# A two-layer language-model tower on one core: first block shared by GpSimd and VectorE, class rows moved into the second attention, banded attention's loads reordered and its sums taken in 32-dim halves

## The chip, the cores and the metric

One core of a Trainium2 chip runs the whole program. The metric is the device time of one execution in microseconds; the time before is the median of three executions. The engines are TensorE (PE in the rows; its weight loads are PEld), VectorE (DVE), ScalarE (ACT), GpSimd (POOL) and SyncE (SP), which here only issues DMAs.

## What is computed

4096 token ids (16 sequences of 256) pass through an embedding and four residual blocks, all in float32, 256 wide:

```
h = take(table, ids)                                   # (16, 256, 256)
h = h + attn0(LN(h))     # causal attention, 16 heads of 16, rotary scaling, l2-normed q and k
h = h + ffn0(LN(h))      # attention, 16 heads of 16; sim(q, guide) per token, scaled by the
                         # sequence's min and max: class = sim > 0.9; tokens attend in their class
h = h + attn1(LN(h))     # banded attention, 16 heads of 64, window 64:
                         #   softmax(q k^T / 8 + band) v, then @ wo + bo
h = h + moe(rmsnorm(LN(h)))   # 8 experts, top 2
```

## The kernel before

The residual stream `hres` stays in SBUF (128 tokens x 32 tiles x 256). The program is a row of blocks; a block ends when all its engines have reached its end, and the engines' order inside a block is written out by hand, with semaphores between them. A loop runs over the 16 sequences ("batches") as a software pipeline: in iteration i, batch c = i is at its scores and sums, b = i+1 at its projections (and maxima), later ones at layer norm.

- Setup block (L251 to L327). VectorE writes constants (memsets), among them the zero rows 96 to 127 of `kst` and `qst` (L286, L288); then it waits for all weight loads and builds the rotated weights. SyncE waits for two memsets and then issues the loads. GpSimd does nothing.
- `attention0(W, 0)` is attn0, `attention0(W, 1)` is ffn0. `gather(j)` (L1308) fetches the two embedding tiles of batch j by indirect DMAs of GpSimd. Its first work is the layer-norm statistics of batch 0 on VectorE (L485).
- `classes(W)` (L1351 to L1390) is a block between the two: three transposes on TensorE, some 16 small instructions on VectorE, which make the class rows `mrow`. ffn0 reads them in the DMAs of `stack(j)` (L883, L885).
- `attention1(W)` is attn1. Its SyncE loads wq, wk, wv and then "rest" (wo, bq, bk, bv, bo); ScalarE, GpSimd and VectorE wait for all of the rest (L1580, L1684 and in the loop). `constants()` builds the band masks on VectorE. Per batch TensorE does scores (L1799, L1808), q, k and v projections (L1712, L1750), row maxima (L1766, L1777), `weighted(c)` (L1829) and `projected` (L1838).
- `weighted(j, c)` handles two heads (c is 0 to 7): `prob` times v gives 64 dims per head, so two heads fill the 128 output partitions of one PSUM tile; `prob` times `ones1` gives each head's sum on the same 64 partitions. psD and psE take turns. ScalarE turns the sums into inverses (`inverse_sums`: Ln at L235, Exp at L236), VectorE multiplies (`scaled`, L1524).

```
for col, ones in ((0, False), (S, True)):       # L1822
    for kb in range(TT):
        for half in range(2):                   # a float32 matmul is two PE instructions
```

Of the kernel before, what the change touches and what calls it, by code (L numbers as in the profile page):

```python
# [16 lines left out]
P = 128  # L17
# [123 lines left out]
def build(nc, a, out):  # L141
    with ExitStack() as ctx:
# [107 lines left out]
        passed = sem("passed")  # L250
        with nc.Block() as blk:  # L251

            wloads = [
                (cst[:, :], a["consts"]),
                (W["wqkv0"][:, :, :], a["w_qkv0"].rearrange("(c p) n -> p c n", p=P)),
# [4 lines left out]
            ]  # L260
            for wo, src in (("wo0", "w_out0"), ("wo1", "w_out1")):
                for j in range(4):
                    wloads.append((W[wo][32 * j:32 * j + D, :, :],
                                   a[src].rearrange("(g j d) n -> j d g n", g=G4, j=4)[j]))

            @blk.sync
            def _(sp):
                sp.dma_start(idx[:, :], a["ids"]).then_inc(idx_in, 16)
                sp.wait_ge(built, 2)
                for dst, src in wloads:  # L270
                    sp.dma_start(dst, src).then_inc(loaded, 16)
                sp.wait_ge(built, 3 + NGEN)
                for par in range(NGEN):
                    sp.dma_start(W["kst"][par][MAX_ROW:MAX_ROW + 3, :, :],
                                 W["part"][0][0:3 * H, 0, 0, :]).then_inc(rows_in, 16)
                sp.wait_ge(rows_in, 16 * NGEN)
                sp.wait_ge(loaded, 16 * len(wloads))
                sp.wait_ge(idx_in, 16)

            @blk.vector  # L280
            def _(v):
# [3 lines left out]
                for par in range(NGEN):  # L285
                    nc.vector.memset(W["kst"][par][96:128, :, :], 0.0).then_inc(built, 1)  # L286
                for par in range(NGEN):
                    nc.vector.memset(W["qst"][par][96:128, :, :], 0.0).then_inc(built, 1)  # L288
# [9 lines left out]
                v.wait_ge(loaded, 16 * len(wloads))  # L298
                v.wait_ge(built, 10 + 2 * NGEN + NV)
                nc.vector.memset(W["half"][0:REG, :], 0.5).then_inc(built, 1)  # L300
                nc.vector.tensor_copy(identb[:, :], ident).then_inc(built, 1)
# [5 lines left out]
                n = 14 + 2 * NGEN + NV  # L307
# [50 lines left out]
        first_signals = {}  # L358
        first_stacks = []
        hT_all = nc.dram_tensor("hT_all", (B, P, DC, S), F32, kind="Internal").ap()  # L360

        def attention0(W, kind):
# [7 lines left out]
            table = a["table"]  # L370
# [28 lines left out]
            def signal(name, per):  # L399

                if name in first_signals:
                    before = first_signals[name]
                    return Signal(before.sem, per, before.at(B, 0))
# [42 lines left out]
            if kind:  # L446
# [4 lines left out]
                x_rows = sem("f_x_rows")  # L451
            if kind == 0:
# [24 lines left out]
            with nc.Block() as blk:  # L477
                @blk.vector
                def _(v):
# [120 lines left out]

                    for i in range(-4, B + 2):
# [259 lines left out]
                def _(sp):  # L861
# [7 lines left out]
                    def stack(j):  # L869
# [10 lines left out]
                        if kind:  # L880
                            mrow = W["mrow"][j:j + 1, :, :]
# [38 lines left out]
                def _(pe):  # L920
# [283 lines left out]

                    def iteration1(i):
                        c, b, a, f = i, i + 1, i + 3, i - 1
                        if live(b):
# [95 lines left out]
                def _(pool):  # L1303
                    def gather(j):
                        if j >= 4:
                            pool.wait_ge(gathered[j % 4], 16 * TT * (j // 4))
                        for t in range(j * TT, (j + 1) * TT):
                            pool.indirect_dma_start(hres[:, t, :], None, table,  # L1308
                                                    bass.IndirectOffsetOnAxis(ap=idx[:, t:t + 1].bitcast(U32), axis=0)
                                                    ).then_inc(gathered[j % 4], 16)  # L1310

# [20 lines left out]
                    if kind == 0:  # L1332
                        for j in range(3):
                            gather(j)
                    for i in range(-4, B):
                        if kind == 0 and 3 <= i + 7 < B:
                            gather(i + 7)
# [6 lines left out]
        def classes(W):  # L1344


            simT, mm, lim, inv = W["simT"], W["mm"], W["lim"], W["inv"]
            step = sem("s_step")
            turned = sem("s_turned")
            with nc.Block() as blk:  # L1350
                @blk.tensor  # L1351
                def _(pe):
                    for t in range(TT):
                        last = nc.tensor.transpose(psD[0:B, t * P:(t + 1) * P],
                                                   W["simc"][:, :].rearrange("p (b t) -> p t b", t=TT)[:, t, :], ident)
                    last.then_inc(turned, 1)
                    pe.wait_ge(step, 3)
                    nc.tensor.transpose(psE[0:2, 0:B], mm[:, :], ident[0:B, 0:B]).then_inc(turned, 1)
                    pe.wait_ge(step, 5)
                    nc.tensor.transpose(psD[0:B, 0:2], lim[:, 1:1 + B], ident[0:2, 0:2]).then_inc(turned, 1)  # L1360

                @blk.vector
                def _(v):
                    v.wait_ge(turned, 1)
                    nc.vector.tensor_copy(simT[:, :], psD[0:B, 0:S]).then_inc(step, 1)
                    v.wait_ge(step, 1)
                    nc.vector.tensor_reduce(mm[:, 0:1], simT[:, REG:S], AX.X, ALU.min, negate=True).then_inc(step, 1)
                    nc.vector.tensor_reduce(mm[:, 1:2], simT[:, REG:S], AX.X, ALU.max).then_inc(step, 1)
                    v.wait_ge(turned, 2)
                    nc.vector.tensor_reduce(lim[:, 0:1], psE[0:2, 0:B], AX.X, ALU.max).then_inc(step, 1)  # L1370
                    v.wait_ge(step, 4)
                    nc.vector.tensor_copy(lim[:, 1:1 + B], lim[:, 0:1].to_broadcast([2, B])).then_inc(step, 1)
                    v.wait_ge(turned, 3)
                    nc.vector.tensor_copy(inv[:, 0:2], psD[0:B, 0:2]).then_inc(step, 1)
                    v.wait_ge(step, 6)
                    nc.vector.tensor_tensor(inv[:, 2:3], inv[:, 1:2], inv[:, 0:1], ALU.add).then_inc(step, 1)
                    v.wait_ge(step, 7)
                    nc.vector.reciprocal(inv[:, 3:4], inv[:, 2:3]).then_inc(step, 1)
                    v.wait_ge(step, 8)
                    nc.vector.tensor_scalar(simT[:, :], simT[:, :], inv[:, 0:1], inv[:, 3:4], ALU.add, ALU.mult).then_inc(step, 1)  # L1380
                    v.wait_ge(step, 9)
                    nc.vector.tensor_scalar(W["crow"][:, :], simT[:, :], 0.9, None, ALU.is_gt).then_inc(step, 1)
                    v.wait_ge(step, 10)
                    nc.vector.memset(W["crow"][:, 0:REG], 1.0).then_inc(step, 1)
                    v.wait_ge(step, 11)
                    for r, (m_, a_) in ((0, (-1.0, 1.0)), (2, (NEG, 0.0)), (3, (-NEG, NEG))):
# [1114 lines left out]
```

## Time and profile before

| | |
|---|---|
| median of 3 executions | 2287.36 us (2282.68 to 2287.71) |
| profiled execution | 2286.46 us, span of its trace 2284.7 us |
| PE, DVE, ACT, POOL busy | 2005.7, 1154.4, 862.7, 636.2 us |
| setup block, to the first work of attn0 | 0 to 29 us |
| attn0 | 29 to 538.7 us |
| classes block | 538.7 to 544.4 us |
| ffn0 | 544.4 to 983.6 us |
| attn1 | 983.6 to 1876 us, of it 812 us from the first to the last batch's scores |
| moe | 1876 us to the end |

A stage in which one engine is busy all the time is worth what that engine's instructions cost; a stage in which all wait is worth what the waited-for thing costs. Busy shares over the whole program say neither.

### The profile page before, as it was taken

To read this page: it belongs to the slowest core of one execution; us is meant where nothing else is said; L and a number is where in the kernel's file an instruction comes from. 1 tells how busy PE (TensorE), PEld (TensorE's weight loads), DVE (VectorE), ACT (ScalarE), POOL (GpSimd) and SP (SyncE) were. 2 spreads that over 40 slices of the span, in tenths; PEclk is the share of its full clock that TensorE was granted. 3 is DMA by queue.
4 is the path that set the end of the run, shared out by engine and by line. 5 is a ranking of instruction groups with operands and counts; after the bars stand their busy time and mean duration, and the time that the engine had idled before them with its cause. 6 is when DMAs were issued, how large, how long until landed. Compare 5 with 4: busy or idle time off the path is not lost. (4 is left out here: it accounts for less than half of the span.)

```text
span 2284.7 us, 43390 instructions
## 1 busy us (share of the span) xinstructions
PE 2005.7 (88%) x17527; PEld 1440.8 (63%) x17527; DVE 1154.4 (51%) x2449; ACT 862.7 (38%) x1711; POOL 636.2 (28%) x610
## 2 busy tenths in 40 slices
PE   2799999985799999759999999999999977399991
PEld 1578888864566666446777777777777756255551
DVE  5466666641667767433232233322323237677776
ACT  1366666641355555413233333333233222032330
POOL 2433333301323233002222222222222220155551
PEclk9899999987899999879999999999999995599995
DMA  3755555512856657020000000000000015022226
GB/s 81 97 73 79 76 71 72 73 27 45 103 72 87 81 77 79 6 86 1 1 1 2 1 2 1 2 1 2 2 1 1 2 38 207 14 70 77 79 77 235
DMA packets 128830, 120.01 MB, mean 53 GB/s; under 512 B 14249, under 2 KB 119225, under 8 KB 128377
## 3 DMA queue, kind: packets, MB, share of 16 engines
q1 hardware_dynamic: 120281, 94.42, 24.8%
q0 software_dynamic: 8352, 22.82, 3.8%
q8 instruction: 142, 2.33, 0.5%
q14 instruction: 55, 0.45, 0.1%
HBM read 43.57 MB, written 21.89 MB: 29 GB/s over the span
## 5 line engine op out<-in xcount | busy, mean ns | idle before, releaser
L1678 POOL TENSOR_SCALAR_AFFINE_SELECT prob<-prob 128x768 f32<-128x768 f32 (+1 forms) x128 | 94.9, 742 | 647.9 <-ACT prob L1608 647.9
L1712 PE MATMUL psC<-hT,w 128*128 128x256 f32 x1024 | 256.2, 395 | 0.8 <-ACT hT L1590 0.8
L1712 PEld LDWEIGHTS psC<-hT,w 128*128 128x128 f32 x1024 | 186.8, 192 | 42.6 <-issue 21.7
L1496 DVE TENSOR_TENSOR kT<-psC,bk 128x512 f32<-128x512 f32 x64 | 44.3, 692 | 227.1 <-PE psC L1712 227.1
L775 ACT ACTIVATE prob<-psC 128x1024 f32<-128x1024 f32 x128 | 130.5, 1020 | 55.9 <-PE psC L1042 50.9
L2278 PE MATMUL psA<-w_up,xT 128*128 x284 | 140.0, 616 | 1.4 <-ACT xT L2321 1.4
L549 DVE TENSOR_REDUCE nmax<-psA 128x4 f32<-128x1024 f32 (+1 forms) x96 | 116.8, 1217 | 32.7 <-PE psA L1011 19.6
L549 DVE TENSOR_REDUCE nmax<-psB 128x4 f32<-128x1024 f32 x96 | 116.9, 1217 | 27.0 <-PE psB L1008 17.4
L1321 POOL CAST part<-qk 128x1024 bf16<-128x1024 f32 x32 | 33.2, 1036 | 334.7 <-ACT qk L749 318.7
L1750 PE MATMUL psC<-w,hT 128*128 128x512 f32 x256 | 122.7, 612 | 0.0
L1838 PE MATMUL psC<-wo,ot 128*128 128x256 f32 x512 | 114.8, 382 | 1.4 <-DVE ot L1524 1.4
L2242 POOL DMA_INDIRECT xb<-flat_rows,tok x71 | 68.9, 970 | 148.7 <-POOLq L2116 123.8
L1838 PEld LDWEIGHTS psC<-wo,ot 128*128 128x128 f32 x512 | 96.1, 190 | 15.4 <-DVE ot L1524 1.6
L1316 POOL TENSOR_TENSOR qk<-qk,qkn 128x1024 f32<-128x1024 f32 x16 | 37.9, 2366 | 239.3 <-ACT qkn L236 239.3
L1008 PE MATMUL psA<-kst,qst 98*128 98x256 bf16 (+1 forms) x448 | 71.0, 266 | 33.9 <-DMA qst<-qkn 13.3
L1608 ACT ACTIVATE prob<-psA 128x768 f32<-128x768 f32 x64 | 51.9, 810 | 122.4 <-PE psA L1808 120.7
L1681 POOL TENSOR_SCALAR_AFFINE_SELECT prob<-prob 128x768 f32<-128x768 f32 (+1 forms) x128 | 94.8, 741 | 8.8
L2248 POOL DMA_INDIRECT y_rows<-yb,dst x71 | 70.1, 987 | 91.3 <-DVE yb L2376 88.0
L1042 PE MATMUL psC<-qst,kst 101*128 101x256 bf16 x512 | 84.5, 277 | 4.7 <-ACT prob L775 3.9
L2327 ACT ACTIVATE sg<-gl 128x256 f32<-128x256 f32 x71 | 29.6, 416 | 156.0 <-DVE gl L2357 156.0
L2296 PE MATMUL psC<-w_down,aT 128*128 x284 | 80.8, 407 | 6.9 <-ACT aT L2333 4.3
L235 ACT ACTIVATE logs<-psD 128x256 f32<-128x256 f32 x64 | 24.5, 383 | 153.1 <-PE psD L1829 153.1
(326 smaller groups left out, 4607.4 us busy)
## 6 DMA issues: line engine op xcount, KB each, us to landing
qst<-part SPq DMA_DIRECT2D x192, 128.0 KB
kst<-part SPq DMA_DIRECT2D x192, 128.0 KB
yk<-y_rows SPq DMA_DIRECT2D x16, 512.0 KB, 6.8
hT_all<-hT SPq DMA_DIRECT2D x16, 256.0 KB, 2.5
hT<-hT_all SPq DMA_DIRECT2D x16, 256.0 KB, 3.2
w_up<-in_mlp_w SPq DMA_DIRECT2D x8, 512.0 KB, 7.3
flat_rows<-z SPq DMA_DIRECT2D x8, 512.0 KB, 4.0
out_h<-hres SPq DMA_DIRECT2D x8, 512.0 KB, 5.1
```

The costliest lines, as they stand in the source:

```text
L549: nc.vector.tensor_reduce(nmax[:, t, h0:h0 + nh], buf_max[n][:, :].rearrange("p (j k) -> p j k", j=nh), AX.X, ALU.max, negate=True).then_i ...
L775: nc.scalar.activation(prob[:, kb, h0:h0 + nh, q0:S], buf_score[n][:, :].rearrange("p (j q) -> p j q", j=nh), ACT.Exp).then_inc(exp_done.s ...
L1008: last = nc.tensor.matmul(buf[:, m * nk:(m + 1) * nk], qst[0:MAX_ROW, h0 + m, t * P:(t + 1) * P], kst[0:MAX_ROW, h0 + m, 0:nk], start=True ...
L1042: last = nc.tensor.matmul(buf[:, m * nq:(m + 1) * nq], kst[0:STACK, h0 + m, kb * P:(kb + 1) * P], qst[0:STACK, h0 + m, q0:S], start=True, ...
L1678: nc.gpsimd.affine_select(tile, tile, pattern=[[0, 4], [1, nq]], compare_op=ALU.is_ge, fill=zero, base=0, channel_multiplier=-1).then_inc( ...
L1681: nc.gpsimd.affine_select(tile, tile, pattern=[[0, 4], [-1, nq]], compare_op=ALU.is_ge, fill=zero, base=WIN - 1, channel_multiplier=1).the ...
L1712: last = nc.tensor.matmul(bank[which][:, x * S:(x + 1) * S], w[:, which, d, c * P:(c + 1) * P], hT[:, d, at:at + S], start=(d == 0), stop= ...
L1750: last = nc.tensor.matmul(bank[u % 2], hT[:, d, at:at + P], w[:, 2, d, half * 512:(half + 1) * 512], start=(d == 0), stop=(d == DC - 1))
L1838: last = nc.tensor.matmul(bank[0][:, t * E:(t + 1) * E], ot[:, c, t * P:(t + 1) * P], W["wo"][:, c, :], start=(c == 0), stop=(c == C1 - 1))
L2248: pool.indirect_dma_start(yrows, bass.IndirectOffsetOnAxis(ap=W["dst"][:, s:s + 1].bitcast(U32), axis=0), yb[s % NYW][:, :], None).then_in ...
L2278: last = nc.tensor.matmul(psU[s % 2], xT[s % 2][:, c * P:(c + 1) * P], w_up[:, c, bass.ds(e, 1), :].rearrange("p a f -> p (a f)"), start=( ...
L2296: last = nc.tensor.matmul(psY[s % 2], aT[s % 2][:, f * P:(f + 1) * P], w_down[:, f, bass.ds(e, 1), :].rearrange("p a n -> p (a n)"), start ...
```

## The change

1. Setup. SyncE issues the constants and qkv weights at once and no longer waits for memsets before them; only the w_out loads still wait for their memsets. GpSimd issues `gather(0)` here and does the six memsets of `kst` and `qst`. VectorE waits only for the first two loads (`first_in`).
2. The classes block is gone. Its three TensorE steps stand at the head of ffn0's iterations -4, -3 and -2 (`classes_turned`), its VectorE part ahead of VectorE's loop, both in psE; SyncE waits for them just before the class-row DMAs of a batch (`step`, 16).
3. attn1's loads are issued as wq, bq, bk, bv, bo, wk, wv, wo. ScalarE waits for the biases only at the first `queries`, TensorE for wo at the first `projected`. VectorE normalises batch 0 before `constants()`.
4. `weighted(j, g)` handles four heads (g is 0 to 3), each on 32 output partitions, in three passes: v dims 0 to 31, v dims 32 to 63 (both in psD), sums (a half of psE, halves in turn). `inverse_sums` and `scaled` run four times in place of eight, `scaled` over 2 x 256 columns. `wo` has its rows permuted on the host to match. psD has no double any more: `weighted(g)` waits for `scaled(g-1)`. Semaphores of ffn0 are reused in attn1.

```diff
+            def _(pool):
+                pool.wait_ge(idx_in, 16)
+                gather(pool, 0)
+                for par in range(NGEN):
+                    nc.gpsimd.memset(W["kst"][par][96:128, :, :], 0.0).then_inc(pooled, 1)
+                for par in range(NGEN):
+                    nc.gpsimd.memset(W["qst"][par][96:128, :, :], 0.0).then_inc(pooled, 1)
...
-                for par in range(NGEN):
-                    nc.vector.memset(W["kst"][par][96:128, :, :], 0.0).then_inc(built, 1)
...
-                v.wait_ge(loaded, 16 * len(wloads))
+                v.wait_ge(first_in, 16 * len(first))
...
                         if kind:
+                            sp.wait_ge(step, n_step)
                             mrow = W["mrow"][j:j + 1, :, :]
...
+                        if i < -1:
+                            classes_turned(i + 4)
...
+                    sp.dma_start(*loads[0]).then_inc(loaded, 16)
                     for dst, src in rest:
                         sp.dma_start(dst, src).then_inc(loaded_rest, 16)
+                    sp.dma_start(*loads[1]).then_inc(loaded_k, 16)
+                    sp.dma_start(*loads[2]).then_inc(loaded_v, 16)
+                    sp.dma_start(W["wo"][:, :, :], ...).then_inc(loaded_o, 16)
...
-                    act.wait_ge(loaded_rest, 16 * len(rest))
...
+                        if j == 0 and u == 0:
+                            act.wait_ge(loaded_rest, 16 * len(rest))
...
+                    def weighted(j, g):
+                        pe.wait_ge(banded.sem, banded.at(j, 2 * g + 2))
+                        if g:
+                            pe.wait_ge(head_out.sem, head_out.at(j, g))
...
+                        for x in range(3):
+                            o = sums_of[g % 2] if x == 2 else psD[:, x * S:(x + 1) * S]
                             for kb in range(TT):
+                                for m in range(4):
+                                    h, position = 4 * g + m, 4 * g + 2 * (m % 2) + m // 2
+                                    q0, nq, d0 = kb * P, (QS, P)[kb], h * D1 + x * D1 // 2
+                                    left = W["ones1"][:, 0:D1 // 2] if x == 2 else v1[j % 2][:, kb, d0:d0 + D1 // 2]
+                                    last = nc.tensor.matmul(o[32 * m:32 * m + 32, q0:q0 + nq], left, prob[:, kb, position, 0:nq],
+                                                            start=(kb == 0), stop=(kb == 1), skip_group_check=True)
```

GpSimd's rows from the start of the setup block into attn0, before (the shape stands at the end of a row, partitions first):

```order
5 L1302 UNCONDITIONAL_BRANCH
6 L1308 DMA hres<-in_table,idx 128x256 x12
7 L1316 ISA
```

VectorE's memsets of the setup block before, in the same notation:

```order
1 L282 MEMSET only 128x1024
2 L283 MEMSET wo 128x1024
3 L284 MEMSET part 128x1024
4 L286 MEMSET kst 32x2048 x3
5 L288 MEMSET qst 32x2112 x3
6 L290 MEMSET vaug 128x1024 x4
```

GpSimd's rows of the same stretch now:

```order
5 L296 UNCONDITIONAL_BRANCH
6 L258 DMA hres<-in_table,idx 128x256 x2
7 L301 MEMSET kst 32x4096 x3
8 L303 MEMSET qst 32x4224 x3
9 L262 UNCONDITIONAL_BRANCH
10 L1377 UNCONDITIONAL_BRANCH
11 L258 DMA hres<-in_table,idx 128x256 x10
```

Two gathers and six memsets moved to GpSimd's setup block. VectorE wrote the bf16 rows as 2048 and 2112 32-bit words; GpSimd's instructions have 4096 and 4224 elements.

TensorE in attn1, four heads of `weighted` before, between projections (L1712):

```order
3843 L1712 MATMUL psC<-hT,w 128x256 x4
3844 L1829 MATMUL psD<-prob,v_1 64x192 x2
3845 L1829 MATMUL psD<-prob,v_1 64x128 x2
3846 L1829 MATMUL psD<-prob,ones 64x192 x2
3847 L1829 MATMUL psD<-prob,ones 64x128 x2
3848 L1712 MATMUL psC<-hT,w 128x256 x4
3849 L1829 MATMUL psE<-prob,v_1 64x192 x2
3850 L1829 MATMUL psE<-prob,v_1 64x128 x2
3851 L1829 MATMUL psE<-prob,ones 64x192 x2
3852 L1829 MATMUL psE<-prob,ones 64x128 x2
```

The same four heads now (L1731 is the projection, L1848 `weighted`):

```order
3745 L1731 MATMUL psC<-hT,w 128x256 x4
3746 L1848 MATMUL psD<-prob,v_0 32x192 x4
3747 L1848 MATMUL psD<-prob,v_0 32x128 x4
3748 L1848 MATMUL psD<-prob,v_0 32x192 x4
3749 L1848 MATMUL psD<-prob,v_0 32x128 x4
3750 L1848 MATMUL psE<-prob,ones 32x192 x4
3751 L1848 MATMUL psE<-prob,ones 32x128 x4
3752 L1731 MATMUL psC<-hT,w 128x256 x4
```

16 matmuls of 64 output rows in two places became 24 of 32 output rows in one place.

SyncE in attn1, before:

```order
513 L1459 DMA w<-in_wq 128x2x1024
514 L1459 DMA w<-in_wk 128x2x1024
515 L1459 DMA w<-in_wv 128x2x1024
516 L1461 DMA wo<-in_wo 128x8x256
517 L1461 DMA bq<-in_bq 128x8
518 L1461 DMA bk<-in_bk 128x8
519 L1461 DMA bv<-in_bv 128x1024
520 L1461 DMA bo<-in_bo 128x256
```

and now:

```order
515 L1483 DMA w<-in_wq 128x2x1024
516 L1485 DMA bq<-in_bq 128x8
517 L1485 DMA bk<-in_bk 128x8
518 L1485 DMA bv<-in_bv 128x1024
519 L1485 DMA bo<-in_bo 128x256
520 L1486 DMA w<-in_wk 128x2x1024
521 L1487 DMA w<-in_wv 128x2x1024
522 L1488 DMA wo<-in_wo 128x8x256
```

The four biases moved ahead of wk, wv and wo.

## Rows read from the trace of the kernel before

**Rows 1.** Busy time of PE, PEld, DVE, ACT, POOL, granted clock, from first to last batch

```profile
1035.10:1847.10 812.00, 812.00 (x8126) 576.51 (x8127) 246.69 (x457) 248.29 (x537) 192.85 (x255) 1.00 0.01 1
```

**Rows 2.** Timeline of TensorE in attn1, one `weighted`: start, us, instruction

```profile
1421.87 0.76 PE L1829 MATMUL psD<-prob,v 128*64 128x192 f32 x8
...
1423.11 1.99 PE L1712 MATMUL psC<-hT,w 128*128 128x256 f32 x8
```

**Rows 3.** Timeline of the last batch: two `weighted` in a row, and its ends

```profile
1852.28 0.76 PE L1829 MATMUL psD<-prob,v 128*64 128x192 f32 x8 [1.10 <-POOL prob L1681]
...
1853.42 0.71 PE L1829 MATMUL psE<-prob,v 128*64 128x192 f32 x8
...
1867.82 7.17 PE L1838 MATMUL psC<-wo,ot 128*128 128x256 f32 x32 [1.39 <-DVE ot L1524]
```

**Rows 4.** Timeline of TensorE in attn0: `weighted` of four heads on 32 rows each

```profile
304.96 0.66 PE L1067 MATMUL psD<-prob,vaug 128*32 128x256 f32 x8
305.41 0.42 PE L1069 MATMUL psD<-prob,vaug 128*32 128x128 f32 x8
305.76 1.98 PE L999 MATMUL psA<-only,cst 128*128 128x512 f32 x4
```

**Rows 5.** Timeline of attn1: an inverse, a `scaled`, an add over 128x512

```profile
1746.98 0.69 DVE L1496 TENSOR_TENSOR kT<-psC,bk 128x512 f32<-128x512 f32 x1 [5.65 <-PE psC L1712]
...
1748.22 0.38 ACT L235 ACTIVATE logs<-psD 128x256 f32<-128x256 f32 x1 [2.53 <-PE psD L1829]
...
1749.09 0.42 DVE L1524 TENSOR_TENSOR ot<-psD,rec 128x256 f32<-128x256 f32 x1 [1.42 <-ACT rec L236]
```

**Rows 6.** Timeline of the setup block and the start of attn0

```profile
1.09 0.91 DVE L282 MEMSET only<- 128x1024 f32 x1 [1.09 <-PEq L2494]
...
27.97 0.62 DVE L324 TENSOR_TENSOR only<-wqkv,only 128x256 f32<-128x256 f32 x1
...
29.08 1.28 ACT L680 ACT_TABLE_LOAD   x1 [29.08 <-PEq L251]
...
34.09 0.89 DVE L485 BATCH_NORM_STATS2 st<-hres 128x6 f32<-128x256 f32 x2 [5.50 <-DMA hres<-in_table,idx]
```

**Rows 7.** Groups of GpSimd: one-input work, two-input work, gathers; total and mean ns

```profile
L1322 POOL TENSOR_TENSOR res<-qk,part 128x1024 f32<-128x1024 f32 x32 | 68.1, 2129 | 2.6
...
L1678 POOL TENSOR_SCALAR_AFFINE_SELECT prob<-prob 128x768 f32<-128x768 f32 x64 | 54.3, 848 | 647.9 <-ACT prob L1608 647.9
...
L1678 POOL TENSOR_SCALAR_AFFINE_SELECT prob<-prob 128x512 f32<-128x512 f32 x64 | 40.6, 635 | 0.0
...
L1308 POOL DMA_INDIRECT hres<-in_table,idx x32 | 31.0, 970 | 37.3 <-POOLq L251 29.4 <-issue 7.3
```

**Rows 8.** DMA issues of the setup: KB each, median us from issue to landing

```profile
idx<-in_ids SPq DMA_DIRECT2D x1, 16.0 KB, 1.9
```

**Rows 9.** Timeline around the classes block

```profile
538.24 0.19 DVE L524 TENSOR_REDUCE simc<-num 128x2 f32<-128x32 f32 x1
...
544.36 3.78 SPq L865 DMA_DIRECT2D qst<-xrow  x6
...
551.68 3.69 PE L982 MATMUL psD<-hT,wqkv 128*128 128x256 f32 x8 [10.28 <-DMA hT<-hT_all]
```

**Rows 10.** Timeline of the start of attn1

```profile
984.13 0.45 SPq L1459 DMA_DIRECT2D w<-in_wk  x1
...
998.75 1.28 ACT L1581 ACT_TABLE_LOAD   x1 [22.45 <-DMA bo<-in_bo]
...
1003.36 16.90 PE L1712 MATMUL psC<-hT,w 128*128 128x256 f32 x64 [0.77 <-ACT hT L1590]
...
1007.15 0.84 ACT L1597 ACTIVATE qT<-psC,bq 128x256 f32<-128x256 f32 x2 [3.51 <-PE psC L1712]
```

**Rows 11.** DMA issues of attn1: KB each, us from issue to landing

```profile
w<-in_wq SPq DMA_DIRECT2D x1, 1024.0 KB, 5.2
w<-in_wk SPq DMA_DIRECT2D x1, 1024.0 KB, 7.3
```

More of the change, by code:

```diff
@@ L250, in build, with gather @@
         passed = sem("passed")
+        first_in = sem("first_in")
+        pooled = sem("pooled")
+        def gather(pool, j):
+            if j >= 4:
+                pool.wait_ge(gathered[j % 4], 16 * TT * (j // 4))
+            for t in range(j * TT, (j + 1) * TT):
+                pool.indirect_dma_start(hres[:, t, :], None, a["table"],
+                                        bass.IndirectOffsetOnAxis(ap=idx[:, t:t + 1].bitcast(U32), axis=0)
+                                        ).then_inc(gathered[j % 4], 16)
         with nc.Block() as blk:
+            first = [(cst[:, :], a["consts"]),
+                     (W["wqkv0"][:, :, :], a["w_qkv0"].rearrange("(c p) n -> p c n", p=P))]
             wloads = [
-                (cst[:, :], a["consts"]),
-                (W["wqkv0"][:, :, :], a["w_qkv0"].rearrange("(c p) n -> p c n", p=P)),
                 (W["wqkv1"][:, :, :], a["w_qkv1"].rearrange("(c p) n -> p c n", p=P)),
@@ L601, in _ @@
+                    if kind:
+                        classes()
                     for i in range(-4, B + 2):
@@ L1203, in iteration0, with classes_turned @@
                             guides()
+                    def classes_turned(n):
+                        if n == 0:
+                            for t in range(TT):
+                                last = nc.tensor.transpose(psE[0:B, t * P:(t + 1) * P],
+                                                           W["simc"][:, :].rearrange("p (b t) -> p t b", t=TT)[:, t, :], ident)
+                        elif n == 1:
+                            pe.wait_ge(step, 3)
+                            last = nc.tensor.transpose(psE[0:2, S:S + B], mm[:, :], ident[0:B, 0:B])
+                        else:
+                            pe.wait_ge(step, 5)
+                            last = nc.tensor.transpose(psE[0:B, S + B:S + B + 2], lim[:, 1:1 + B], ident[0:2, 0:2])
+                        last.then_inc(turned, 1)
                     def iteration1(i):
                         c, b, a, f = i, i + 1, i + 3, i - 1
+                        if i < -1:
+                            classes_turned(i + 4)
                         if live(b):
@@ L1341, in _ @@
                             bias(i)
[L1344 to L1386, printed above, removed]
-                        nc.vector.tensor_scalar(W["mrow"][:, r, :], W["crow"][:, :], m_, a_, ALU.mult, ALU.add).then_inc(step, 1)
-                    nc.vector.tensor_copy(W["mrow"][:, 1, :], W["crow"][:, :]).then_inc(step, 1)
-                    v.wait_ge(step, 15)
-                    nc.vector.memset(W["mrow"][:, 1, 0:REG], 0.0).then_inc(step, 1)
-                    v.wait_ge(step, 16)
@@ L1546, in _ @@
                             scaled(c, 0)
-                            scaled(c, 1)
-                        if live(l):
+                        if live(l) and l:
                             normalised(l)
@@ L2421, in build @@
         attention0(W, 0)
-        classes(W)
         attention0(W, 1)
```

181 lines of the change are left out of this document (95 added, 86 removed).

## Prediction

> **What bounds the kernel now.** I read the busy time by stretch first, because the program is a row of blocks with different limits, and then the timeline at each place that the change touches. From the first to the last batch of attn1 TensorE is busy for all of 812.00 us at granted clock 1.00, which is 15 batches of 54.13 us, while VectorE, ScalarE and GpSimd are busy for 247, 248 and 193 us [rows 1]. There a microsecond less of TensorE work is a microsecond less of time, as long as no new wait opens. The other three places are different: hardly anything computes there. In the setup block VectorE works from 1.09 to 28.59 us, the next block starts at 29.08, and its first work starts only at 34.09, when the first embedding tiles land [rows 6]. The classes block lies between 538.43 and 544.36 [rows 9]. In attn1 ScalarE waits 22.45 us for the last bias, to 998.75, and TensorE starts projecting at 1003.36 [rows 10]. These stretches are chains, and each is worth what its last link waits for. The sum is made against the profiled execution, 2286.46 us; the median of the runs is 0.9 above it.
>
> **`weighted` in attn1.** Before, one `weighted` (two heads, a pass for v and one for the sums) takes 1.24 us, from 1421.87 to the next instruction at 1423.11 [rows 2]; two in a row follow each other after 1.14 us (1852.28 to 1853.42) [rows 3]. So a pass of eight instructions (192 and 128 columns) is 0.57 us, and going from 128 output rows to 64 and back costs 0.10 us. Four heads cost 2 x 1.24 = 2.48 us. After, four heads are three passes of sixteen instructions each. What such a pass costs depends on whether four tiles of 32 output rows run at once. attn0 shows it: 16 instructions on 32 rows each, 8 with 256 columns and 8 with 128, take from 304.96 to 305.76 = 0.80 us with the way in and out [rows 4]. The first eight take 0.45 us for 256 columns, 1.76 ns per column, so 320 columns are 0.56 us: the same pass time with twice the heads. I take 3 x 0.57 + 0.10 = 1.81 us; attn0's whole row scaled by columns gives more, (0.80 - 0.10) / 384 x 320 = 0.58 per pass and 1.85 in all; with the way in and out free it would be 1.71. The gain is 0.67 us per four heads, 2.7 us per batch, and 15 x 2.7 = 40.2 us for the batches that follow one another (bounds 38 and 46).
>
> The Trainium skill ("TensorEngine Tiling (Array Packing)", Instruction Overhead) speaks against the change: every matmul costs some 60 cycles whatever it streams, and there are 32 more matmuls per batch, two instructions each. Were all 64 added one after another at 2.4 GHz, that would be an estimated 1.6 us per batch, and the gain 1.1 instead of 2.7. The rows of attn0 do not show it: there eight instructions start per 0.45 us with nothing lost.
>
> **The new waits there.** psD is single now, so `weighted(g)` waits until `scaled(g-1)` has read it. After a `weighted` ends (1748.11) the inverse starts at 1748.22 and `scaled` at 1749.09 [rows 5]; the wider `scaled` is about the 0.69 us of an add over 128x512 from PSUM. So psD is free some 1.7 us after its last matmul, and by the order of TensorE at least one projection of 1.9 us and more stands between two `weighted`, in most places two and four score units. I price this wait at nothing; what hides it is that TensorE work, and where ScalarE or VectorE were still in other work it would show (a rival below). Half the inverses and half the `scaled` instructions (64 of each fewer) lie on engines with room and are worth nothing by themselves. In the last batch nothing fills the gaps: it takes 15.5 us from 1852.28 to 1867.82 [rows 3] and stays a chain of exponentials, band selects and sums; I follow it with 1.81 per `weighted` and gain 1.1 us there. Together 41.3 us.
>
> **Start of attn1.** TensorE's first projection of q is done at 1007.1, and then that of k starts [rows 10]. Now ScalarE is not held by the biases: statistics, deviations, normalisation and transposes end about 4.5 us after the block starts at 983.6, wq lands after 5.2 [rows 11], q is projected at the slow clock (3.7 us, 1003.36 to 1007.1), and then k needs wk. Before, wk landed 7.3 us after 984.13, so at 991.4, and 2.6 us after wq per 1 MB. Now 0.64 MB of biases stand ahead of it: 1.6 us, and about 0.5 for the two small ones. k starts at about 993.5 in place of 1007.1: 13.6 us, of which I give back 0.6 for a clock that is raised later. `constants()` moves behind VectorE's normalisation; TensorE needs its masks only at the maxima, after the 16.9 us of projections of the same row, which covers it. -13.0 us (bounds 11 and 14.5).
>
> **Classes.** The block of 5.9 us (538.43 to 544.36 [rows 9]) goes; what began at 544.36 begins at about 538.75, -5.6. The steps come back inside ffn0. TensorE waits first for SyncE's six row DMAs (3.78 us of issue and some 1.9 to land, as for the ids [rows 8]), then transposes and waits for three VectorE instructions, about 2 us, so projects at 7.7 to 7.9 us into the block instead of 7.3 (551.68 less 544.36). 0.6 comes back: -5.0 us (bounds 4 and 5.6). The last steps run behind the first projections, and SyncE needs `step` 16 only after it has issued 12 stack DMAs, far later.
>
> **Setup.** VectorE loses six memsets and the late wait, and is done earlier by all of them. GpSimd is the new end. The ids are issued at 0.8 and land 1.9 later [rows 8]; two gathers of 0.97 and 0.3 between [rows 7] end at 5.3. Then come memsets of 4096 and 4224 elements: not half as many 32-bit words as on VectorE, as the order above shows. No GpSimd memset of size is in the trace. The nearest rows are its selects, 848 ns for 768 elements and 635 for 512 [rows 7]: 0.83 ns per element and 0.21 us fixed. That gives 3.6 and 3.7 us, 22.0 for six, and the end at 27.4, with the 0.49 us of the block's change 27.9 in place of 29.08: -1.2 us only. Bounds: two elements per cycle would give 0.42 ns, 11.6 us for six, and the block's end at 17.5; the rate of its two-input work (2129 ns for 1024) gives 8.7 us each, 52 in all. I take the selects, the simplest one-input work. Beside it stands the Trainium skill ("VectorE: DVE Perf Modes", Zero memsets can be issued as uint32): a memset costs a cycle per element whatever the type, and the 32-bit form is VectorE's; no row here shows it for GpSimd. The batch-0 tiles are in SBUF when attn0 starts, so the statistics start with the block instead of 5.0 us later (34.09 less 29.08 [rows 6]); ScalarE's 1.28 us table load fits behind them. -5.0 us. Together -6.2 us.
>
> **Sum.** 41.3 + 13.0 + 5.0 + 6.2 = 65.5 us; 2286.46 - 65.5 = 2221 us.
>
> **Rivals.**
> - GpSimd's memsets are fast (two elements at a time). For it: same bytes as VectorE's 32-bit form. Against it: its one-input rows. Setup ends 10 us earlier: 2211.
> - They are as slow as its two-input work: +30, 2251. Against it: a memset reads nothing.
> - The single psD shows: `scaled` comes late because VectorE or ScalarE is inside other work. With 1 us at three places per batch +48, 2269; I know no place where the 1.7 us isn't covered.
> - A start is worth less than its head says, because another chain (a DMA, `constants()`, the later gathers) was just behind it: +10, 2231.
> - The one with the other sign: tiles of 32 rows run only two at a time where the columns are short, so that a pass takes 1.14 us. `weighted` is then 3.5 us against 2.48, +66 us over 64 of them, less the 24 of the three starts: 2328, slower. It decides from a pass of 0.93 us on (2.48 + 24/64 = 2.86 for three passes). Against it: [rows 4].
>
> **How the numbers follow.** Forecast, 2214 to 2228: 0.57. Fast memsets 0.15, slow ones 0.07, a start worth less 0.12, psD 0.05, two at a time 0.04. The range takes in the first, fast memsets and the lesser start: 2208 to 2234, which leaves out 0.16. A measurement tells 0.3% (7 us) from no change. Faster 0.95, same 0.02, slower 0.03.
>
> **What would show it.** The batch period in attn1 51.4 us with TensorE still always busy; a `weighted` of 1.8 us, and no wait of TensorE on `ot`. GpSimd memsets of 3.6 us and attn0's statistics at 28. The first projection of k at about 10 us into attn1, waiting on wk. ffn0's first projection 8.2 us after attn0's last similarity, as against 13.2 (551.68 less 538.43). It is wrong if the period falls by less than 2 us, or if the memsets are off by half.

## The result, and the profile after

| | before | changed |
|---|---|---|
| median | 2286.77 us (4 runs, 2282.68 to 2287.71) | 2213.69 us (4 runs, 2212.3 to 2214.51) |
| ratio to before | | 0.9683, 95% interval 0.9666 to 0.97 |
| profiled span | 2284.7 us | 2210.6 us |

73 us faster, where 66 were forecast; 2221 us was the forecast, 2213.7 is the time. The two spans differ by 74.1 us. Cut at marks that both programs have, this is where they came from:

| stretch | before | changed | saved | forecast |
|---|---|---|---|---|
| start to the first statistics of attn0 | 34.09 | 27.14 | 6.95 | 6.2 |
| first statistics to the first projection of ffn0 | 517.59 | 509.45 | 8.1 | 5.0 |
| rest of ffn0 | 432.00 | 432.33 | -0.3 | |
| start of attn1 to the first scores | 51.39 | 42.36 | 9.0 | 13.0 |
| 15 batches of attn1 | 812.08 | 761.92 | 50.2 | 40.2 |
| last batch, to the start of its last add to `hres` | 27.89 | 26.89 | 1.0 | 1.1 |
| the rest of the program | 409.69 | 410.46 | -0.8 | |

The batches first, by the view of busy time by stretch (the columns of [rows 1]). The answer to [rows 1]:

```profile
1011.30:1773.20 761.90, 761.90 (x9086) 544.55 (x9087) 238.84 (x397) 200.53 (x417) 192.93 (x255) 1.00 0.01 2
```

TensorE is still never idle and the clock is still 1.00: 15 batches of 50.80 us instead of 54.14. No wait on `ot` has opened in them. The timeline of TensorE, the answer to [rows 2]:

```profile
1321.93 1.99 PE L1731 MATMUL psC<-hT,w 128*128 128x256 f32 x8
1323.86 1.29 PE L1848 MATMUL psD<-prob,v 128*32 128x192 f32 x32
1324.97 0.73 PE L1848 MATMUL psE<-prob,ones 128*32 128x192 f32 x16
1325.63 1.99 PE L1731 MATMUL psC<-hT,w 128*128 128x256 f32 x8
1327.46 0.49 PE L1818 MATMUL psA<-nT,sel 128*128 128x192 bf16 x4
```

`weighted` takes 1.77 us for four heads (1323.86 to 1325.63), as forecast (1.81). But the two projections of the same eight instructions are not alike: the one ahead of `weighted` takes 1.93 us (1321.93 to 1323.86), the one ahead of scores 1.83 (1325.63 to 1327.46).

In the last batch one wait on psD's reader does appear, between two `weighted` with nothing else to do, and the wait for the end is as in [rows 3]:

```profile
1789.38 1.29 PE L1848 MATMUL psD<-prob,v 128*32 128x192 f32 x32 [1.77 <-DVE ot L1551]
...
1792.89 7.17 PE L1859 MATMUL psC<-wo,ot 128*128 128x256 f32 x32 [1.67 <-DVE ot L1551]
```

The setup block, in order of time, the answer to [rows 6]:

```profile
2.71 1.11 POOL L258 DMA_INDIRECT hres<-in_table,idx  x1 [2.18 <-DMA idx<-in_ids]
...
5.12 10.55 POOL L301 MEMSET kst<- 32x4096 bf16 x3
...
8.67 3.50 DVE L323 CAST identb<-cst 128x128 bf16<-128x128 f32 x1
...
8.80 3.43 DVE L324 CAST causal<-cst 128x128 bf16<-128x128 f32 x1
...
12.15 3.61 DVE L325 CAST causal<-cst 128x128 bf16<-128x128 f32 x1
...
15.63 10.81 POOL L303 MEMSET qst<- 32x4224 bf16 x3
...
20.91 0.64 DVE L346 TENSOR_TENSOR only<-wqkv,only 128x256 f32<-128x256 f32 x1
...
27.14 0.89 DVE L511 BATCH_NORM_STATS2 st<-hres 128x6 f32<-128x256 f32 x2 [5.59 <-PEq L262]
```

GpSimd's memsets end at 26.44, near the 27.4 of the forecast, VectorE is done 5 us earlier, and the statistics wait for the block's end and for no DMA. The surprise is on VectorE: three small casts take 3.4 to 3.6 us each, and the third ends at 15.76, where the three memsets of `kst` do (15.67). Two further instructions that VectorE starts beside the third cast also end with it (3.48 and 3.28 us); the same two take 0.3 us later on, while GpSimd fills `qst`.

The classes, now in ffn0, the answer to [rows 9]:

```profile
529.07 0.19 DVE L550 TENSOR_REDUCE simc<-num 128x2 f32<-128x32 f32 x1
...
529.54 3.77 SPq L923 DMA_DIRECT2D qst<-xrow  x6
...
534.50 0.60 PE L1268 MATMUL psE<-cst,simc 128*16 128x128 f32 x2 [8.12 <-DMA qst<-xrow]
...
536.37 0.18 PE L1272 MATMUL psE<-cst,mm 16*2 16x16 f32 x1 [1.26 <-DVE mm L633]
536.59 3.71 PE L1041 MATMUL psD<-hT,wqkv 128*128 128x256 f32 x8
```

From the last similarity to ffn0's first projection it is 7.5 us instead of 13.4 (538.24 to 551.68 in [rows 9]). Inside the block nothing came back: SyncE's first row DMA is issued at 529.54 and the projection starts 7.05 us later, as against 7.32 before (544.36 to 551.68). The row DMAs have landed after 5.0 us, and the two class steps fill the time up to the projection.

The start of attn1, the answer to [rows 10] and, in the second fence (DMA issues: KB, us to landing), to [rows 11]:

```profile
971.30 0.43 SPq L1486 DMA_DIRECT2D w<-in_wk  x1
...
973.83 3.54 PE L1731 MATMUL psC<-hT,w 128*128 128x256 f32 x8 [1.12 <-DMA w<-in_wq]
...
981.12 15.36 PE L1731 MATMUL psC<-hT,w 128*128 128x256 f32 x56 [3.74 <-DMA w<-in_wk]
```

```profile
w<-in_wq SPq DMA_DIRECT2D x1, 1024.0 KB, 4.9
w<-in_wk SPq DMA_DIRECT2D x1, 1024.0 KB, 9.8
...
bv<-in_bv SPq DMA_DIRECT2D x1, 512.0 KB, 6.2
bo<-in_bo SPq DMA_DIRECT2D x1, 128.0 KB, 7.7
```

Nothing waits for the biases alone any more, and the projection of k now waits for wk: TensorE waits 3.74 us for it, in the middle of its first row. The clock shows what that costs behind it, by stretch of the changed kernel:

```profile
973.80:981.10 7.30, 3.54 (x8) 2.52 (x8) 5.02 (x6) 1.23 (x4) 1.26 (x1) 0.73 0.84 315
981.10:996.30 15.20, 15.18 (x56) 12.71 (x57) 2.72 (x5) 2.52 (x6) 0.00 (x0) 0.80 0.26 91
```

The 56 instructions that follow q take 15.4 us at a mean granted clock of 0.80, which is a stretch at 1.2 GHz and a stretch at 2.4 GHz. In the kernel before q and the rest ran in one piece of 16.90 us for 64 [rows 10], of which q had 3.7 (granted clock 0.50) and the 56 others 13.2 (0.92).

### The profile page after: what moved, and what is told of

It reads as the page before. It is cut to its first block and busy times, and to the rows that moved or that the text cites. A ratio compares the mean times of both kernels' runs of the same rounds, so it can differ in the third digit from the quotient of the medians.

```text
span 2210.6 us, 45170 instructions
## 1 busy us (share of the span) xinstructions
PE 1951.0 (88%) x18551; PEld 1407.0 (64%) x18551; DVE 1146.7 (52%) x2379; ACT 811.8 (37%) x1583; POOL 657.7 (30%) x616
## 5 line engine op out<-in xcount | busy, mean ns | idle before, releaser
L1731 PE MATMUL psC<-hT,w 128*128 128x256 f32 x1024 | 254.2, 395 | 4.9 <-DMA w<-in_wk 3.7
L1731 PEld LDWEIGHTS psC<-hT,w 128*128 128x128 f32 x1024 | 188.8, 193 | 47.3 <-issue 19.2
L235 ACT ACTIVATE logs<-psE 128x256 f32<-128x256 f32 x64 | 24.6, 384 | 208.3 <-PE psE L1848 208.3
L1067 PE MATMUL psA<-kst,qst 98*128 98x256 bf16 (+1 forms) x448 | 70.3, 264 | 33.4 <-DMA qst<-qkn 12.9
L1551 DVE TENSOR_TENSOR ot<-psD,rec 128x512 f32<-128x512 f32 x64 | 44.1, 689 | 104.5 <-ACT rec L236 104.5
```

The lines of the kernel that those rows point to most:

```text
L1067: last = nc.tensor.matmul(buf[:, m * nk:(m + 1) * nk], qst[0:MAX_ROW, h0 + m, t * P:(t + 1) * P], kst[0:MAX_ROW, h0 + m, 0:nk], start=True ...
L1731: last = nc.tensor.matmul(bank[which][:, x * S:(x + 1) * S], w[:, which, d, c * P:(c + 1) * P], hT[:, d, at:at + S], start=(d == 0), stop= ...
```

## The experiments

In the expectations, theory A is the account given above and theory B a rival to it. The changed kernel ran twice under different labels, nine executions from 2211.74 to 2214.51 us. Differences below are between medians, with 2213.69 for the changed kernel. Four experiments (heads outermost, gather late, classes as a block, wk before the biases) ran on one chip, where the kernel before had a median of 2287.71, 0.9 above its median beside the changed kernel. Measured from it, the three slower ones would be 0.9 us less slow and the faster one 0.9 faster, so these four differences are known to about 1 us.

**Only `weighted`.** The kernel before with the changed `weighted`, `scaled`, `inverse_sums` and the permuted wo, and nothing else.

```diff
-                        for col, ones in ((0, False), (S, True)):
+                        for x in range(3):
...
                             for kb in range(TT):
-                                for half in range(2):
+                                for m in range(4):
```

> The kernel before with only the four-head weighted of 32-row tiles (and its inverses, scaled and permuted wo). Theory A (the 15 full batches lose 3.3 us each as in the trace of the changed kernel, whatever the starts do): 50 to 51 us faster than before, about 2236. Theory B (part of the 3.3 us belongs to the other edits or to the clock): about 41 us faster, 2246, as the prediction had it for the batches.

Measured: 2234.78 us (2233.44 to 2237.4), ratio 0.9778 (0.9762 to 0.9795), the period 50.80 as in the changed kernel. This part alone brings 52 us of the 73, 3.34 us per batch and not 2.7, as theory A has it.

**64 rows, always in pairs.** The kernel before, with the heads left on 64 output rows in two passes, but its eight separate `weighted` per batch put together at four places (and VectorE's and ScalarE's order with them, and one row maximum ahead of the last pair).

```diff
                             weighted(c, 0)
+                            weighted(c, 1)
                         if live(b):
                             queries(b, 1)
                         if live(c):
-                            weighted(c, 1)
                             scores(c, 4)
```

> The kernel before with its 64-row weighted unchanged in width, but two of them always together, at the four places where the changed kernel has its one. Theory A (each separate place costs about 0.2 us: some 0.1 inside weighted, some 0.1 in the projection before it): four places fewer per batch, 0.8 us per batch, about 12 us faster than before, and the rest of the 3.3 us per batch is the third pass in place of a fourth. Theory B (the number of places costs nothing, the excess is in the narrow tiles): no change, within 2 us.

Measured: 2269.96 us (2268.3 to 2274.5), ratio 0.9934 (0.9917 to 0.995), 17 us faster than before, where theory A had 12 and B nothing; the period is 53.02. A pair, from its first instruction to the projection behind it:

```profile
1376.31 0.77 PE L1827 MATMUL psD<-prob,v 128*64 128x192 f32 x8
...
1378.63 3.72 PE L1710 MATMUL psC<-hT,w 128*128 128x256 f32 x16
```

2.32 us where two separate ones take 2.48 [rows 2]. Four places fewer bring 1.12 us per batch, 0.28 each: 0.16 inside the pair and about 0.1 in the projection ahead of it. The 0.1 is there throughout the full batches, in this kernel, in the one before and in the changed one: eight projection instructions ahead of a `weighted` take 1.92 us, ahead of scores 1.83. The rest, 53.02 to 50.80, is four times 2.32 less 1.77. So a third of the batch's gain has nothing to do with tiles of 32 rows.

**Heads outermost.** The changed kernel, its 16 instructions of a pass in another order: the four of one tile before the next tile's.

```diff
-                            for kb in range(TT):
-                                for m in range(4):
+                            for m in range(4):
+                                for kb in range(TT):
```

> The changed kernel with the loop over the four heads outside the one over the two key blocks, so that four instructions in a row go to the same 32 output rows. Theory A (each tile of 32 rows has its own queue, as the rows of the first attention suggest, written in this order): a weighted stays 1.77 us, no change. Theory B (TensorE starts instructions in the order written and one that meets a busy tile holds the next): a pass takes up to 2 us instead of 0.55 and the kernel is 50 us or more slower.

Measured: 2218.3 us (2217.48 to 2219.75), ratio 0.97 (0.9684 to 0.9716), 4.6 us more than the changed kernel.

```profile
1385.07 1.33 PE L1848 MATMUL psD<-prob,v 128*32 128x192 f32 x32
...
1386.89 0.48 PE L1731 MATMUL psC<-hT,w 128*128 128x256 f32 x1
```

1.82 us instead of 1.77, and the period 51.01 instead of 50.80, 3.25 us over 15 batches of the 4.6. Theory B with its 50 us is out, and theory A, which expected no change at all, is off by this little. Had each tile to wait for the one ahead of it, a pass would have been far longer; the tiles run side by side in either order, and the order costs 3% of a `weighted`.

**Words on GpSimd.** The changed kernel, with the six memsets written as 32-bit words.

```diff
-                    nc.gpsimd.memset(W["kst"][par][96:128, :, :], 0.0).then_inc(pooled, 1)
+                    nc.gpsimd.memset(W["kst"][par][96:128, :, :].bitcast(F32), 0.0).then_inc(pooled, 1)
...
```

> The changed kernel with GpSimd's six zero memsets written as float32 words, half as many elements. Theory A (GpSimd takes 0.85 ns per element whatever its size): memsets of 1.8 us, GpSimd done near 16 us, the first statistics at about 17 to 22 us (VectorE's casts are then the end), 5 to 9 us faster than the changed kernel. Theory B (its cost goes by bytes): no change. Within A, if VectorE's casts are held off by a running GpSimd memset, the first cast still takes until a memset ends.

Measured: 2203.41 us (2202.66 to 2205.99), ratio 0.964 (0.9624 to 0.9656), 10.3 us less than the changed kernel: theory A, with more than the 5 to 9 us that it gave. GpSimd's groups in the changed kernel (total us, mean ns), then in this one, then this one's timeline:

```profile
L303 POOL MEMSET qst<- 32x4224 bf16 x3 | 10.8, 3639 | 0.0
L301 POOL MEMSET kst<- 32x4096 bf16 x3 | 10.6, 3556 | 0.0
```

```profile
L303 POOL MEMSET qst<- 32x2112 f32 x3 | 5.6, 1902 | 0.0
L301 POOL MEMSET kst<- 32x2048 f32 x3 | 5.4, 1830 | 0.0
```

```profile
8.67 0.22 DVE L323 CAST identb<-cst 128x128 bf16<-128x128 f32 x1
...
8.80 1.91 DVE L324 CAST causal<-cst 128x128 bf16<-128x128 f32 x1
...
17.41 0.89 DVE L511 BATCH_NORM_STATS2 st<-hres 128x6 f32<-128x256 f32 x2 [0.53 <-PEq L262]
```

0.86 to 0.87 ns per element in the one, 0.89 to 0.90 in the other: the time goes by elements, not bytes. The first statistics come at 17.41, 9.7 us earlier. The second cast takes 1.91 us instead of 3.43, as the memset beside it is half as long; the first starts 0.1 us before the end of a memset and takes 0.22.

**Memsets back on VectorE**, behind its first three memsets and ahead of those of `vaug`; the gather stays in the setup block.

```diff
-                    nc.gpsimd.memset(W["kst"][par][96:128, :, :], 0.0).then_inc(pooled, 1)
...
+                    nc.vector.memset(W["kst"][par][96:128, :, :], 0.0).then_inc(pooled, 1)
...
```

> The changed kernel with the six memsets back on VectorE, ahead of its other ones; the first gather stays in the setup block on GpSimd. Theory A (the setup block's end by GpSimd at 26.5 us is worth little, the 7 us come from the gather): VectorE ends near 28, the first statistics at about 28.5, the time 1 to 2 us above that of the changed kernel. Theory B (sharing the block is the larger part): 5 us or more above. VectorE's casts should take 0.2 us each here, not 3.5, if it is GpSimd's memsets that hold them.

Measured: 2216.73 us (2214.23 to 2218.37), ratio 0.9695 (0.9679 to 0.9712), 3.0 us more than the changed kernel by the medians; its fastest execution is inside the other's spread. That lies between theory A (1 to 2 us) and theory B (5 or more); at the place itself it is A:

```profile
22.02 0.23 DVE L323 CAST identb<-cst 128x128 bf16<-128x128 f32 x1
...
29.09 0.89 DVE L511 BATCH_NORM_STATS2 st<-hres 128x6 f32<-128x256 f32 x2 [0.53 <-PEq L262]
```

Statistics at 29.09 instead of 27.14, as [rows 6] let expect (the block ended at 29.08 before too). With GpSimd idle the cast takes 0.23 us, so the 3.5 us above are GpSimd's doing. The gather's early issue alone brings 5.0 of the 6.95 us of this stretch (34.09 to 29.09), the memsets' move to GpSimd the other 1.95.

**Gather late.** The changed kernel with `gather(0)` back in attn0, behind the memsets.

```diff
                 pool.wait_ge(idx_in, 16)
-                gather(pool, 0)
...
-                        for j in range(1, 3):
+                        for j in range(3):
```

> The changed kernel with the gather of batch 0 put back to the start of the first attention. GpSimd's memsets then start 2.5 us earlier. Theory A (the gather's 5 us latency sits on the chain): the block ends 2.4 us earlier, the statistics come 5 us after it, so 2.5 us slower than the changed kernel. Theory B (the gather in the setup block is hidden anyway by other things): 2.4 us faster.

Measured: 2217.32 us (2216.13 to 2217.99), ratio 0.9693 (0.9677 to 0.9709), 3.6 us more.

```profile
2.68 10.56 POOL L300 MEMSET kst<- 32x4096 bf16 x3 [2.16 <-DMA idx<-in_ids]
...
29.44 0.89 DVE L510 BATCH_NORM_STATS2 st<-hres 128x6 f32<-128x256 f32 x2 [10.34 <-DMA hres<-in_table,idx]
```

The memsets start 2.4 us earlier, and the statistics still 2.3 later, waiting for the gather's DMA: 4.7 us is what its early issue hides, 2.4 its own price on GpSimd's chain. This is theory A. The casts say more about who holds them: they start at 8.67 and 8.80 as before, the second memset now ends at 9.64, and they take 1.05 and 0.98 us, so they end at 9.72 and 9.78. In the changed kernel that memset ends at 12.08 and they end at 12.17 and 12.23.

**Classes as a block again**, all else as changed.

```diff
         attention0(W, 0)
+        classes(W)
         attention0(W, 1)
```

> The changed kernel with the class rows as a block of their own again. Theory A (what the traces show: 5.6 to 5.9 us): 2219 to 2220. Theory B (a part of the trace's difference is the clock at the end of the first attention, which comes by chance): less than 4 us.

Measured: 2217.57 us (2215.6 to 2218.19), ratio 0.9697 (0.9681 to 0.9713), 3.9 us more.

```profile
529.29 0.19 DVE L549 TENSOR_REDUCE simc<-num 128x2 f32<-128x32 f32 x1
...
542.71 3.75 PE L1037 MATMUL psD<-hT,wqkv 128*128 128x256 f32 x8 [10.25 <-DMA hT<-hT_all]
```

13.4 us from similarity to projection against 7.5: 5.9 at the place itself, as theory A has it, of which 2 do not arrive at the end. By its total of 3.9 us the run would be theory B's. In its profile attn1's start is 1.7 us and the rest of the program 1.6 shorter than in the changed kernel. The 1.7 us are the clock: TensorE waits for wk there as well (3.31 us), but the 15 us behind the wait have a granted clock of 0.90 where the changed kernel has 0.80. Why, and whether it comes with the edit, one profile does not tell; for the 1.6 us there is no reason known.

**wk before the biases.**

```diff
                     sp.dma_start(*loads[0]).then_inc(loaded, 16)
+                    sp.dma_start(*loads[1]).then_inc(loaded_k, 16)
                     for dst, src in rest:
                         sp.dma_start(dst, src).then_inc(loaded_rest, 16)
-                    sp.dma_start(*loads[1]).then_inc(loaded_k, 16)
```

> The changed kernel with the load of wk put ahead of the four biases. Theory A (the head of the third attention waits for wk, 3.7 us, and the gap also leaves the clock low for the projections behind it, some 2 us): k starts right behind q, the projections to the first maximum take 17 us instead of 22.5, 5 to 6 us faster than the changed kernel. Theory B (only the gap counts): 3.7 us. Theory C (the biases, now later, hold ScalarE's first queries and so the second q): 1 us or nothing.

Measured: 2210.19 us (2209.68 to 2210.47), ratio 0.9663 (0.9647 to 0.9679), 3.5 us less.

```profile
977.26 5.32 PE L1731 MATMUL psC<-hT,w 128*128 128x256 f32 x16 [1.24 <-DMA w<-in_wq]
...
982.40 0.30 ACT L235 ACTIVATE sd<-mv,eps 128x2 f32<-128x2 f32 x1 [5.76 <-DVE mv L1498]
...
983.56 0.84 ACT L1621 ACTIVATE qT<-psC,bq 128x256 f32<-128x256 f32 x2 [0.63 <-DMA bo<-in_bo]
...
984.45 10.63 PE L1731 MATMUL psC<-hT,w 128*128 128x256 f32 x48 [1.88 <-ACT qT L1621]
```

q and k now run in one piece, and all 64 instructions take 15.95 us (5.32 and 10.63) instead of 18.90 (3.54 and 15.36); from attn1's start to the first scores it is 37.66 us, 4.7 less. wk lands 7.2 us after its issue at 972.69, which is 7.7 us into the block (it begins at 972.2) and not 12.2, so the delay was the biases' doing. TensorE waits 1.88 us for ScalarE to add the first bias. Of this only 0.63 is a wait for the biases. Ahead of it ScalarE stands 5.76 us at the deviations of the second batch, which come first in its order and need statistics that VectorE makes only after `constants()`. At the end 3.5 arrive, 4.4 by the kernel before on the same chip: between theory B (3.7) and theory A (5 to 6). The clock does come back with the gap, as A has it: the 48 instructions behind the 1.88 us run at 1.00. In this profile ffn0 is 3.2 us longer, for which the edit gives no reason; 2.7 of it arise in ffn0's first 60 us, where the granted clock is 0.50, 0.67 and 0.96 in three stretches in which the changed kernel has 0.63, 0.83 and 1.00.

**Both: words, and only bq ahead of wk.** The loads go wq, bq, wk, bk, bv, bo, wv, wo; the first `queries` waits for bq alone; the memsets are as in the words experiment.

```diff
                     sp.dma_start(*loads[0]).then_inc(loaded, 16)
-                    for dst, src in rest:
+                    sp.dma_start(*rest[0]).then_inc(loaded_bq, 16)
+                    sp.dma_start(*loads[1]).then_inc(loaded_k, 16)
+                    for dst, src in rest[1:]:
                         sp.dma_start(dst, src).then_inc(loaded_rest, 16)
-                    sp.dma_start(*loads[1]).then_inc(loaded_k, 16)
...
```

> The changed kernel with two edits: GpSimd's zero memsets as float32 words, and attn1's loads in the order wq, bq, wk, bk, bv, bo, wv, wo, ScalarE's first queries waiting for bq alone. Theory A (the first is worth the 10 us already seen; the second removes both the 3.7 us gap ahead of k and the 1.9 us wait for the last bias, and the low clock after them): the stretch from attn1's first statistics to its first scores 35 to 37 us instead of 42.4, the time 2197 to 2199. Theory B (the small load of bq is itself what delays wk): the stretch stays above 39 us and the time at 2201 or more.

Measured: 2200.73 us (2198.16 to 2200.86, 5 runs), ratio 0.9629 (0.9616 to 0.9643). It beats both kernels, the changed one by 12.7 us on the same chip.

```profile
965.65 5.25 PE L1732 MATMUL psC<-hT,w 128*128 128x256 f32 x16 [1.17 <-DMA w<-in_wq]
...
970.88 0.29 ACT L235 ACTIVATE sd<-mv,eps 128x2 f32<-128x2 f32 x1 [5.77 <-DVE mv L1499]
...
972.19 10.63 PE L1732 MATMUL psC<-hT,w 128*128 128x256 f32 x48 [1.29 <-ACT qT L1622]
```

```profile
w<-in_wk SPq DMA_DIRECT2D x1, 1024.0 KB, 6.6
```

wk lands 6.6 us after its issue instead of 9.8, and the start takes 36.92 us, inside theory A's 35 to 37. The median is not inside A's 2197 to 2199, though the execution that was profiled is (2198.16); the first statistics of attn0 come at 18.72 here and not at 17.41. The expectation took the 1.88 us for a wait for the last bias. 1.29 of it is left, because ScalarE still stands at the second batch's deviations until 970.88. No run moved them behind the first `queries`.

**The changed kernel again**, on the chip of the last one.

> The changed kernel itself, beside the combined one on the same chip: 2213 to 2215. Both theories expect the same; it is the measure for the combined kernel, and its profile says how much the two first attentions vary from one execution to the next with nothing changed (1 to 3 us, if the differences of earlier profiles there come by chance).

Measured: 2213.42 us (2211.74 to 2214.47, 5 runs), ratio 0.9685 (0.9672 to 0.9699). Between the changed kernel's two profiles (spans 2210.6 and 2212.7) the stretch from the first statistics to ffn0 differs by 2.3 us, 509.45 and 511.77, and no other by 0.5.

## Why the prediction came out as it did

The time was in the range and the forecast 7 us too slow. By its steps:

- **Right: `weighted`.** 1.77 us against 1.81. Four tiles of 32 rows do run side by side, as [rows 4] said. The rival with the other sign falls (its turning point, by its own sum (2.86 - 0.10) / 3, is a pass of 0.92 us and not 0.93). The parts of the 1.81 were off in opposite directions, and that they met is luck: a pair less a single `weighted` in full batches (2.32 less 1.24) makes a pass 0.54 us, not 0.57, and the way in and out 0.16, not 0.10. The Trainium skill ("TensorEngine Tiling (Array Packing)", Instruction Overhead) gives each matmul some 60 cycles of overhead, weighed in the prediction at 1.6 us per batch if they add up one after another. They do not: a pass of 16 instructions on 32 rows takes 1.77 / 3 = 0.59 us with its share of the way in and out, a pass of 8 on 64 rows 1.24 / 2 = 0.62.
- **Mis-sized: the batch.** The term "gain 0.67 us per four heads, 2.7 us per batch" was 3.34 measured, 10 us over 15 batches. The step that failed is "going from 128 output rows to 64 and back costs 0.10 us". I measured that cost inside `weighted` alone, and from the last batch, and put the projection ahead of it at nothing. The pair in a full batch saves 0.16 inside, and the projection ahead of each place takes 0.1 us more than one ahead of scores. With 4 x (0.16 + 0.09) + 4 x (2.32 - 1.77) = 1.0 + 2.2 it is 3.2; the last 0.1 is not placed. The Trainium skill, same page, Key Properties, says that a change of tiling mode drains TensorE; that each separate place costs 0.25 us here agrees with it, though no run shows a drain itself.
- **Right: no psD wait.** None in a full batch; one of 1.77 us in the last, which gained 1.0 all the same (1.1 forecast).
- **Mis-sized: attn1's start.** 9.0 us against 13.0. The step that failed is "1.6 us, and about 0.5 for the two small ones" for the biases ahead of wk. wk landed at 981.1, 12.2 us after the block's start at 968.9; in the kernel before it was 7.8 (983.6 to 991.4). The biases delayed it by 4.4 and not 2.1, and with wk ahead of them it lands after 7.7 again. The two small ones were priced right (bq and bk land within 0.4 us of wq). The other two were not, though priced by their bytes: bv lands 7.65 us into the block, 2.4 after bk, and bo, a quarter of bv's size, 1.9 after that. Why they take so long stays open. And "I give back 0.6 for a clock that is raised later" was 2.2 us (15.4 less 13.2 for the 56 instructions). 2.3 + 1.6 = 3.9 of the missing 4.0. Putting wk ahead brought 4.7 us back at the place.
- **Right in sum: setup.** 6.95 us against 6.2: the selects were the right rows for a memset (3.56 and 3.64 us against 3.6 and 3.7). The rival of fast memsets falls as told. What the price missed is that it is one per element: as words they are half.
- **Right in place, with luck beside it: classes.** 5.9 us at the place against 5.0. The step "0.6 comes back" did not happen: the row DMAs were in after 5.0 us and not 5.7, and the projection came 0.3 us earlier in the block than before, not 0.6 later. The stretch that holds them gained 8.1; of the other 2.2 us, as much goes and comes between two executions of the changed kernel, so I don't count them as the change's. In the three profiles of kernels with the old first half it is 515.7 to 517.6 us, in the eight with the new one and the classes in ffn0 509.5 to 513.2. Put back as a block, the classes cost 3.9 at the end.

The forecast of the gain was 8.6 us short by the two profiles, and that it was no worse is partly luck: the terms were short by 10 in the batches, by 3 in the stretch with the classes and by 1 in the setup, and 4 too much at attn1's start; 1 more is lost where nothing was forecast.

## What to carry to other kernels

Price an instruction that runs in another tile shape from its first instruction to the end of what follows, and with the instruction ahead of it as well: the saving of fewer places can be a third of the gain. When a load is moved behind smaller ones, don't price these by their bytes (0.64 MB took 4.4 us here, 1 MB behind them 2.6), and look at who waits for it in the middle of its work, because the pause can be paid again in TensorE's clock. Where an engine seems to wait for a load, look at what else stands ahead in its order. When work moves to another engine, price it in that engine's elements, and look at what the first engine's short instructions then wait for.

## What the runs showed of the hardware

- A GpSimd memset took 3.56 us for 4096 bf16 elements and 1.83 for the same bytes as 2048 words, 0.86 to 0.90 ns per element over both shapes.
- VectorE's f32 to bf16 casts in SBUF, 0.22 us alone, took 3.43 to 3.61 us while GpSimd ran its memsets, and 1.91 beside shorter ones, and each ended within 0.2 us of the end of one of those memsets; VectorE's memsets in the same block were not longer (0.91 us). The Trainium skill ("SBUF — State Buffer", Who interferes with whom) says that the two engines share a port pair that one instruction holds to its end, and names the kinds of VectorE operation that need it; the casts agree. It cost nothing here, since GpSimd ended last.
- The class steps on VectorE, now beside GpSimd's work in ffn0, showed the same. The same step in the kernel before, then in the changed kernel, and last what GpSimd ran beside it there:

```profile
542.42 0.28 DVE L1382 TENSOR_SCALAR qkn<-qkn 16x256 f32<-16x256 f32 x1
```

```profile
545.65 2.17 DVE L647 TENSOR_SCALAR qkn<-qkn 16x256 f32<-16x256 f32 x1
```

```profile
545.55 2.13 POOL L1389 TENSOR_TENSOR res<-qk,part 128x1024 f32<-128x1024 f32 x1
```

- Six profiles have TensorE pause 3.4 to 4.1 us for wk after its first eight projections at a granted clock near 0.50; the next 56 took 14.6 to 15.2 us at 0.80 to 0.83. Without a pause (three profiles) they took 12.9 to 13.0 us at 0.92 to 0.93. So the pause was paid again with 1.5 to 2.3 us, except with the classes as a block (3.31 us of pause, then 13.6 us at 0.89). A pause of 1.88 or 1.29 us after sixteen projections was followed by a granted clock of 1.00.
